# First tiles of a fused mixing, convolution and expert kernel: orders on three engines changed, and the table of mixing weights read back in tile 1

## The diff under test

SOON goes from 5 to 3: tiles 3 and 4 take their weights from mix_all, and TensorE waits for the table before tile 3's mixing, not at the end of step 3. SyncE issues the store of mix_b at the end of step 0 (was: start of step 2), and the four loads of mix_all at the start of step 1, ahead of the load of x and the moves of that step (was: step 2, behind them). On GpSimd the load of wconv_s goes to ScalarE's queue, the products of tiles 3 and 4 go away, and a product of step 1 would stand last. On VectorE low_part(LB_FILL) changes places with mix_blocks(1, 1), and in step 1 low_part(NF2 + 2) comes after y_sum.

```diff
--- before.py
+++ after.py
@@ -38,7 +38,7 @@
 L1W = HALF + P + E1
 XQ = 16 * SPT
 EARLY = 4 * P
-SOON = 5
+SOON = 3
 REST = 3
 LOWEST = -3.4028234663852886e38
 
@@ -365,9 +365,13 @@
             sp.dma_start(bbase_s[:], b_base.partition_broadcast(P)).then_inc(in_rows, 16)
 
             def body(i, par):
-                if isinstance(i, int) and i == 2:
-                    sp.wait_ge(mixb_ready, 2)
-                    sp.dma_start(mix_dram, mix_b[:].rearrange("b i o -> b (i o)")).then_inc(mixb_out, 16)
+                if isinstance(i, int) and i == 1:
+                    sp.wait_ge(mixb_out, 16)
+                    sp.wait_ge(mix_zero, 4)
+                    for s in range(SPT):
+                        rows_s = slice(s * C, (s + 1) * C)
+                        sp.dma_start(mix_all[rows_s, :, rows_s],
+                                     mix_dram.rearrange("(t s) (i o) -> s i t o", s=SPT, o=C)[s]).then_inc(mix_in, 16)
                 if once(i):
 
                     if not isinstance(i, int) or i + 2 < NT:
@@ -384,13 +388,9 @@
                     part = (B * C - EARLY) // REST
                     cols = slice(EARLY + i * part, B * C if i == REST - 1 else EARLY + (i + 1) * part)
                     sp.dma_start(rows[:, cols], rows_dram[cols].partition_broadcast(P)).then_inc(rows_in[1], 16)
-                if isinstance(i, int) and i == 2:
-                    sp.wait_ge(mixb_out, 16)
-                    sp.wait_ge(mix_zero, 4)
-                    for s in range(SPT):
-                        rows_s = slice(s * C, (s + 1) * C)
-                        sp.dma_start(mix_all[rows_s, :, rows_s],
-                                     mix_dram.rearrange("(t s) (i o) -> s i t o", s=SPT, o=C)[s]).then_inc(mix_in, 16)
+                if isinstance(i, int) and i == 0:
+                    sp.wait_ge(mixb_ready, 2)
+                    sp.dma_start(mix_dram, mix_b[:].rearrange("b i o -> b (i o)")).then_inc(mixb_out, 16)
                 if once(i - 2):
 
                     if final(i - 2):
@@ -406,7 +406,6 @@
 
         @block.gpsimd
         def _(pool):
-            pool.dma_start(wconv_s[:], wconv.rearrange("o i k -> o (i k)")).then_inc(in_conv, 16)
             pool.memset(ident[:], 0.0).then_inc(ident_zero, 1)
             pool.wait_ge(ident_zero, 1)
             pool.affine_select(out=ident[:], in_=ident[:], compare_op=ALU.not_equal, fill=1.0, base=0,
@@ -492,7 +491,7 @@
                     for j in range(2):
                         pool.tensor_tensor(columns_of(x1b[:, 1 - par])[:, j], shifted(j), columns_of(bbase_s[:])[:, j],
                                            ALU.add).then_inc(x1b_done, 1)
-                if isinstance(i, int) and i + 3 < SOON:
+                if isinstance(i, int) and i != 1 and i + 3 < SOON:
                     make_prod(i + 3)
                 if once(i + 1):
                     if not once(i - 1):
@@ -507,6 +506,8 @@
                     pool.wait_ge(y32_done, i + 2)
                     pool.wait_ge(yhi_done, i + 2)
                     pool.tensor_tensor(y_lo[:], y32[:], y_hi[:], ALU.subtract).then_inc(ylo_done, 1)
+                if isinstance(i, int) and i == 1 and i + 3 < SOON:
+                    make_prod(i + 3)
 
             iterate(pool, body)
 
@@ -514,6 +515,7 @@
         def _(act):
             act.dma_start(b0_s[:], b0.rearrange("(p a) -> p a", a=1)).then_inc(in_mlp[0], 16)
             act.dma_start(b1_s[:], b1.rearrange("(p a) -> p a", a=1)).then_inc(in_mlp[1], 16)
+            act.dma_start(wconv_s[:], wconv.rearrange("o i k -> o (i k)")).then_inc(in_conv, 16)
             act.dma_start(b2_s[:], b2.partition_broadcast(P)).then_inc(in_mlp[2], 16)
             act.wait_ge(ident_ready, 1)
             act.activation(h1T[:, 0:1], ident[:, 0:1], ACT.Gelu).then_inc(table_loaded, 1)
@@ -776,8 +778,8 @@
                             .to_broadcast([P, GP, NP, CG])).then_inc(wctx_copied, 1)
             mix_sums(1, 0)
             mix_sums(1, 1)
+            low_part(LB_FILL)
             mix_blocks(1, 0)
-            mix_blocks(1, 1)
             dve.wait_ge(in_ebias, 16)
 
             def turned_low(t):
@@ -898,7 +900,7 @@
                 if once(i - 2):
                     turned_low(i - 2)
                 if isinstance(i, int) and i == 0:
-                    low_part(LB_FILL)
+                    mix_blocks(1, 1)
                 if isinstance(i, int) and i == 1:
                     mix_blocks(2, 0)
                     mix_blocks(2, 1)
@@ -934,15 +936,15 @@
                     for gp in range(GP):
                         dve.tensor_tensor(chunk_major(c_lo, gp), turned(i - 1, gp), chunk_major(c_hi, gp), ALU.subtract)\
                             .then_inc(clo_done, 1)
-                if isinstance(i, int) and i == 1:
-                    low_part(NF2 + 2)
                 if once(i - 2):
                     out_sum(i, par, 1)
                 if once(i + 1):
                     y_sum(i + 1)
+                if isinstance(i, int) and i == 1:
+                    low_part(NF2 + 2)
                 if isinstance(i, int) and i == 0:
                     low_part(NF1 + 1)
-                if isinstance(i, int) and i < 2:
+                if isinstance(i, int) and i < 2 and soon(i + 2):
                     mix_sums(i + 2, 0)
                     mix_sums(i + 2, 1)
                 if isinstance(i, int) and i == 0:
@@ -1080,6 +1082,8 @@
                     pe.wait_ge(mixw_done, (t + 1) * 2)
                     weights = mix_w[:].rearrange("p b o -> p (b o)")
                 else:
+                    if isinstance(t, int) and t == SOON:
+                        pe.wait_ge(mix_in, 16 * SPT)
                     weights = mix_all[:, bass.ds(t, 1), :].rearrange("p t o -> p (t o)")
 
                 if once(t - 2):
@@ -1245,8 +1249,6 @@
                         mm.then_inc(done, 1)
                 if isinstance(i, int) and i == 1:
                     pe.wait_ge(y32_done, 3)
-                if isinstance(i, int) and i == FIRST - 1:
-                    pe.wait_ge(mix_in, 16 * SPT)
 
             iterate(pe, body)
```

## What the kernel has to compute

```python
# layer 0: mixing weights of each sample from its condition vector
h = gelu(gelu(cond @ W0 + b0) @ W1 + b1)
att = softmax(h @ W2 + b2)                          # 128 x 8
agg_w = einsum('bk,koi->boi', att, weight)          # 128 x 32 x 32
y = einsum('boi,bih->boh', agg_w, x) + (att @ bias_k)[:, :, None]
x = x + y @ W_up.T + (low-rank term of the top expert of 4)
# layer 1: grouped convolution along h, then a second expert layer
c = conv1d(x, w, groups=4, padding=4) + ctx + bias
x = x + c @ W_base.T + b_base + (weighted low-rank terms of the top 2 experts of 8)
```

## Baseline

| | |
|---|---|
| median of 3 runs | 362.41 us (362.24 to 362.56) |
| profiled execution, its own time / its span | 362.85 / 361.1 us |
| TensorE busy | 349.1 us (97%) |
| VectorE / GpSimd / ScalarE busy | 240.7 (67%) / 198.3 (55%) / 137.9 us (38%) |
| granted TensorE clock | 1.0 |
| TensorE's wait for condT, the first copy of VectorE | 0.9 us, to 4.43 us |
| wconv_s: issued by GpSimd, landed, copied by VectorE | 1.3 us, 2.5 us later, 4.22 us |
| xq_hi by ScalarE / xq_lo by GpSimd, mean of one | 0.42 / 0.75 us |

### Profiler output for the unedited kernel

The page is one execution under the profiler, slowest core; times in us unless marked ns, Lnnn a source line. Parts: engine busy times, 40 slices in busy tenths (PEclk is TensorE's granted clock), DMA queues, the critical chain, the costliest instruction groups (busy, mean ns, idle before and its releaser), DMA issues.

```text
span 361.1 us, 9178 instructions
## 1 busy us (share of the span) xinstructions
PE 349.1 (97%) x2607; PEld 342.5 (95%) x2607; DVE 240.7 (67%) x985; ACT 137.9 (38%) x413; POOL 198.3 (55%) x230
## 2 busy tenths in 40 slices
PE   4989899999999999999999999999999999999996
PEld 3877899999999999999999999999999999999985
DVE  5787886776666676766666676766666766666664
ACT  4465333434333334334332433343333343343431
POOL 5588554556654454566644454566544555666440
PEclk9999999999999999999999999999999999999999
DMA  7745559323334333333334333333333233232321
GB/s 149 210 124 126 107 141 183 86 72 81 88 88 88 63 64 73 78 74 87 88 88 88 59 58 81 75 79 88 88 88 79 59 64 78 74 85 59 61 60 60
DMA packets 54221, 31.91 MB, mean 88 GB/s; under 512 B 43628, under 2 KB 44444, under 8 KB 54208
## 3 DMA queue, kind: packets, MB, share of 16 engines
q1 hardware_dynamic: 39344, 27.42, 31.5%
q10 hardware_dynamic: 14560, 3.86, 7.4%
q0 software_dynamic: 304, 0.48, 0.6%
HBM read 14.28 MB, written 8.93 MB: 64 GB/s over the span
## 4 chain that ended last, share of the span: by engine, by line
PE 82%; DVE 2%; DMA 2%; issue 1%; POOL 1%; SPq 1%; ACT 0%; ACTq 0%; DVEq 0%; POOLq 0%
PE ps_base L1238 19%; PE ps_up L1026 16%; PE ps_base L1243 9%; PE ps_up L1031 8%; PE ps_mix L1088 7%; PE ps_mix L1048 6%; PE ps_conv L1048 6%; PE ps_base L1210 6%; PE ps_up L1073 2%; DMA xq<-x1s 2%; PE ps_turn L1057 1%; PE ps_turn L1065 1%; SPq L322 1%; PE ps_up L1102 1%; POOL y_lo L509 0%
## 5 line engine op out<-in xcount | busy, mean ns | idle before, releaser
L509 POOL TENSOR_TENSOR y_lo<-y,y_hi 128x512 fp32r<-128x512 f32 x30 | 38.7, 1291 | 113.8 <-ACT y_hi L571 113.8
L1238 PE MATMUL ps_base<-base_hi,c_hi 128*128 128x392 f32 (+1 forms) x248 | 75.7, 322 | 0.8 <-DVE ot L835 0.5
L1238 PE MATMUL ps_base<-base_lo,c_hi 128*128 128x392 f32 (+1 forms) x248 | 73.0, 311 | 0.0
L1026 PE MATMUL ps_up<-up_hi,y_hi 128*128 128x292 f32 (+1 forms) x248 | 68.9, 301 | 0.0
L1026 PE MATMUL ps_up<-up_lo,y_hi 128*128 128x292 f32 (+1 forms) x248 | 66.8, 290 | 0.0
L484 POOL TENSOR_TENSOR xq_lo<-xq,xq_hi 128x260 fp32r<-128x260 f32 x64 | 47.7, 746 | 23.6 <-ACT xq_hi L553 23.5
L493 POOL TENSOR_TENSOR x1b<-x1s,bbase_s 128x256 f32<-128x256 f32 x64 | 56.9, 915 | 0.0
L1238 PEld LDWEIGHTS ps_base<-base_hi,c_hi 128*128 128x128 f32 x248 | 46.7, 188 | 1.3 <-DVE ot L835 0.7
L1026 PEld LDWEIGHTS ps_up<-up_hi,y_hi 128*128 128x128 f32 x248 | 47.0, 190 | 0.8 <-ACT y_hi L571 0.8
L553 ACT ACTIVATE xq_hi<-xq 128x260 fp32r<-128x260 f32 x64 | 27.0, 422 | 53.8 <-DMA xq<-x1s 53.8
L571 ACT ACTIVATE y_hi<-y 128x512 fp32r<-128x512 f32 x32 | 20.2, 633 | 70.0 <-DVE y L709 70.0
(11 more groups left out here) (219 smaller groups left out, 685.2 us busy)
## 6 DMA issues: line engine op xcount, KB each, us to landing
xt<-in_x SPq DMA_DIRECT2D x32, 256.0 KB, 2.7
out_x<-ot SPq DMA_DIRECT2D x31, 256.0 KB, 2.0
xq<-x1s SPq DMA_DIRECT2D x158, 32.5 KB, 2.1
xq<-x1s ACTq DMA_DIRECT2D x96, 32.5 KB, 2.2
rows<-agg_rows SPq DMA_DIRECT2D x2, 597.0 KB, 4.6
wbase_raw<-in_L_ffn_W_base SPq DMA_DIRECT2D x2, 512.0 KB, 7.4
rows<-agg_rows SPq DMA_DIRECT2D x1, 598.0 KB, 4.8
wup_raw<-in_L_ffn_W_up ACTq DMA_DIRECT2D x2, 256.0 KB, 5.9
```

Source lines behind the costliest of these rows:

```text
L509: pool.tensor_tensor(y_lo[:], y32[:], y_hi[:], ALU.subtract).then_inc(ylo_done, 1)
L1026: pe.matmul(into, y_hi[:, k], w[:, k, cols], start=(k == 0 and w is up_hi), stop=False, skip_group_check=True)
L1238: pe.matmul(ps_base[:, j, 0:width], c_hi[:, q], w[:, q, j, 0:width], start=(q == 0 and w is base_hi), stop=False, skip_group_check=True)
```

## Forecast, written ahead of the run

The prediction took TensorE, busy for 97% of the span, as the bound. About 1.5 us removed, given back on SyncE's queue with 0.5 us more, less the estimate's spread: net +0.3 us, 362.7 us, 80% range 361.0 to 364.5.

## On the chip

The kernel needs nearly the same time, 0.43% less.

The changed kernel takes 361.16 us (median of 14 runs, 360.27 to 361.94) against 362.56 us before (14 runs, 362.15 to 363.55): ratio 0.9957, 95% interval 0.9944 to 0.9969. It is faster by 0.43%, where +0.1% was forecast: inside the range given (361.0 to 364.5 us), but the other way. The profiled execution took 360.71 us, 0.45 us under its median; that of before took 362.85 us, 0.29 us over its own. So the two traces show 0.74 us more than the 1.40 us between the medians, and their spans differ by 2.2 us.

The account below looks back on a forecast made before the run.

Parts of the forecast that it names:

- the loss that was forecast against them: SyncE's queue: later moves start tile 1's last convolution pair at about 46.0, not 45.5 us, giving back 1.5 us plus 0.5.
- lb_w's order: VectorE: subtraction for lb_w before the weight blocks' second halves closes the 0.9 us wait before turn_z; about 0.55 us gain.
- y_lo of tile 2: GpSimd without a product behind tile 1's sums, VectorE taking y before the last fill: the 1.0 us wait goes.
- the 1.5 us that the forecast removed: TensorE: two waits closed, before turn_z (about 0.55 us gain) and for y_lo (1.0 us).
- the start: Earlier identity gives almost nothing: tap weights, third on ScalarE's queue, land about when they did; turn_taps holds later steps.
- the size of SyncE's delay: SyncE's queue: store lands in 5 us, four loads issue in 3.3 us, tile 1's moves start near 39.7, not 37.5 us.
- its case for the other side: Store lands in 4 us, loads issue in 2, moves start as before, no convolution waits: 360.9 us; faster given 0.31.
- The mechanism itself: SyncE's queue: the table's store and loads, placed ahead, delay tile 1's moves, hence xq_lo and its last convolution pair.

## Review

### Why the prediction was wrong

**The main cause.** The kernel went from 362.56 to 361.16 us because three TensorE waits of the first 45 us were closed or shortened by moving work, and the loss that was forecast against them did not come. By the times the largest part is VectorE's order, which now fills lb_w (the low part of the low-rank weights) before it is needed, and it is the only one of the three whose effect is clear of the spread: made alone on the kernel before it gave a ratio of 0.9975 (0.9958 to 0.9993, 0.9 us), and put back alone it raised the changed kernel from 0.9957 to 0.9986. In the traces the transpose that waited for lb_w (turn_z of tile 0) gains 0.62 us.

**What was right.** The prediction took 0.55 us from lb_w's order, and 0.62 us came. It took 1.0 us from y_lo of tile 2 (the low part of its mixing output), no longer held behind tile 4's product on GpSimd, and the wait did close, with 1.03 us gained at that place. About a third was lost again by tile 1's last convolution pair (0.34 us). With the table's old use kept, moving the product back to its old place cost 0.48 us further down the trace and 0.34 us in the time, inside the spread. That the whole change came to 1.40 us, close to the 1.5 us that the forecast removed, is partly chance: it holds the start, 0.48 us in the traces, that the forecast put at almost nothing, and lacks that third.

**The step that failed: the size of SyncE's delay.** The prediction said that the table's store (5 us, estimated) and loads (3.3 us) would hold the DMA moves of tile 1 from x1s to xq until 39.7 us and give 2 us back. The store landed after 3.0 us, the loads were issued in 2.29 us, the table was complete 1.0 us sooner than assumed (29.98, not 31.0 us), since TensorE was already some 1.5 us ahead there, and the moves started at 36.21 us, 0.3 us behind the x1s they need (35.91 us). Of the 3.5 us between 39.7 and 36.2 us, the store makes 2.0, the table 1.0 and the loads 0.9 us, less 0.4 us by which the load of x took longer. The 6.0 us read before belonged to a store issued 0.6 us behind a broadcast load of 597 KB; the new place has 1.5 us more between the two. That this distance is the cause is likely but not shown, as no run changes it alone. The prediction had lowered 6.0 to 5; its case for the other side, 4 us, 2 us and a time of 360.9 us, was nearer the truth. The Trainium skill, page "DMA: Bandwidth & Descriptors", section "Anatomy of one DMA — SWDGE (gpsimd) path", gives 2.0 us and bytes at 436 GB/s: an estimate of 3.2 us for 512 KB on another issuing path (GpSimd's); the store here, issued by SyncE, at 3.0 us lies close to it.

**The mechanism itself was real.** With the store done twice, the loads came 1.7 us later, the moves 1.6 us later, and TensorE waited 1.6 us for tile 1's data; the kernel took 362.72 us (ratio 0.9996, 0.9975 to 1.0017) and the gain was gone. So in the changed kernel SyncE's queue comes just in time, 0.3 us behind x1s, and a store about 2 us longer would have been paid by TensorE. A smaller delay costs less: in the trace with only the load of wconv_s put back the store landed after 3.7 us and the moves started 1.05 us behind x1s, yet tile 1's last convolution pair came only 0.21 us later after the y_lo products than in the changed kernel.

**A second step failed: the start.** The prediction held that the earlier identity gives almost nothing, as the tap weights land when they did and their transposes (turn_taps) hold the later steps. They did land about then (VectorE copied them at 4.12, before at 4.22 us). But VectorE, done with the identity sooner, copied condT at 3.52 instead of 4.07 us, so TensorE's first product of condT came 0.47 us earlier, and the two operations that scale the tap weights (taps_q) took 1.81 us, not 2.21 us. Both had to come sooner for the transposes to start 0.48 us earlier: TensorE had work ahead of them until 6.57 us before, and taps_q ended at 6.63 us. With only the load of wconv_s put back on GpSimd the transposes came at 6.69 us again and the kernel took 361.84 us (0.9972, 0.9959 to 0.9984).

**What the early table brought: nothing beyond what an order brings.** It does away with tile 4's product on GpSimd, and so closes the wait for y_lo; but with SOON, store and loads put back, that product placed last and the other orders kept, the kernel took 361.21 us (0.9947, 0.9932 to 0.9962), level with the change. VectorE's 240.7 us of work became 235.8 us, but no TensorE wait hung on the difference. Nor did the early loads cost TensorE anything to be seen: tile 1's last convolution pair starts 2.39 us after the y_lo products without them and 2.31 us with them.

**What stays open.** The 0.38 us gained in tile 0's mixing in the two profiled executions belongs to no part: that mixing took 1.11 to 1.71 us from trace to trace, in no order with the start. The start and the product's place are shown in the traces; by the times alone their intervals overlap the neighbours'. With the load of wconv_s put back, 0.53 us of what the trace lost by turn_z is a wait for the expert bias, and no run shows whether the moved load causes it. VectorE's y of tile 2 ahead of the last fill was not tried alone.

### What to carry to other kernels

Where one engine is busy for nearly the whole span, list its single waits in the ramp and look at what the releasing engine did just before: moving one independent operation behind the awaited one can be worth more than removing work. A transfer's time read in one place of the trace is not its time in another: before it is moved, see what was on the DMA engines beside it, and price both cases. When a queue's blocking wait is pulled forward, compare it with the moment at which the next entry could have started anyhow; at most the excess is lost.

### What the runs showed of the hardware

- The same 512 KB store landed in 3.0 to 3.7 us with 2.1 us between it and a 597 KB load on the same queue, and in 5.0 to 6.0 us with 0.6 us between them (the kernel before, the two with the table's old use and the one with lb_w's order alone). The four loads after it were issued in 2.3 us in the first place and in 4.1 to 4.4 us in the second. No run changes the distance alone.
- taps_q, VectorE's scaling of 32x1024 elements from SBUF to SBUF, took 2.21 to 2.27 us where GpSimd worked until 6.09 or 6.14 us, and 1.71 to 1.90 us where it had finished at 4.95 us. In each of the eight traces one of its two operations ran beside GpSimd's clearing of x1s: that one took 1.05 to 1.58 us and ended 0.54 or 0.55 us behind the clearing, while the other took 0.73 to 0.76 us. The Trainium skill, page "SBUF — State Buffer", section "🔬 SBUF: two separate sides", says that a VectorE operation in a two-port mode and a GpSimd operation take a shared port pair by an exclusive lock, the later one waiting; the durations go the way of that rule, but no run here moves the clearing alone.
- The weight loads of tile 0's mixing had a median of 333 ns before and 192 ns after, and the profile gives a granted clock of 1.00 (its upper level, 2.4 GHz) in both stretches. With lb_w's order put back the median was 333 ns, with the load of wconv_s put back 192 ns. Across the eight kernels' traces that mixing took 1.11 to 1.71 us, up to 0.6 us beside the changes measured here.
